# First feature convolution of a graph network: f16 part products in place of fp32 weight products

**Profile.** One profiled execution on the slowest core, in us unless ns is written; L12 is line 12 of the kernel. 1 busy time (PEld: TensorE's weight loads), 2 busy tenths in 40 slices (PEclk: granted clock), 3 DMA queues, 4 the chain that ended last, 5 costly groups with the idle time before them and its releaser, 6 DMA issues.

```text
span 1750.5 us, 30063 instructions
## 1 busy us (share of the span) xinstructions
PE 1456.3 (83%) x8781; PEld 924.3 (53%) x8781; DVE 1108.5 (63%) x3298; ACT 574.6 (33%) x956; POOL 937.1 (54%) x1273
## 2 busy tenths in 40 slices
PE   5999999977899679969778979946988888888874
PEld 3555555456445275547656767633554444444443
DVE  5999999843534525652332372446988888787876
ACT  1444444321211101101001063214655555555551
POOL 0322222477777777767770000047777777777770
PEclk9999999978899889967669788977999999999997
DMA  4211111210111250111000000036333333333340
GB/s 107 63 59 58 58 58 58 63 12 2 35 42 42 71 135 21 31 46 23 2 3 2 1 1 22 1 75 84 94 90 88 87 89 87 88 86 89 86 102 14
DMA packets 127184, 95.12 MB, mean 54 GB/s; under 512 B 54454, under 2 KB 112851, under 8 KB 126995
## 3 DMA queue, kind: packets, MB, share of 16 engines
q1 hardware_dynamic: 97858, 69.58, 14.2%
q0 software_dynamic: 27648, 24.55, 7.4%
q10 hardware_dynamic: 1608, 0.06, 0.1%
HBM read 72.98 MB, written 21.13 MB: 54 GB/s over the span
## 4 chain that ended last, share of the span: by engine, by line
PE 46%; POOL 21%; DVE 13%; issue 10%; DMA 4%; ACT 3%; POOLq 2%; DVEq 0%; ACTq 0%; SPq 0%
POOL adj L578 20%; PE ps L1501 18%; PE ps L1553 6%; DVE H L677 5%; PE ps L1396 3%; PE ps L1699 2%; PE ps L1595 2%; PE ps L1679 2%; PE ps L1527 2%; PE ps L1402 2%; PE ps L1609 2%; PE ps L1425 2%; POOLq L522 2%; DVE H L678 1%; ACT adj L1312 1%
## 5 line engine op out<-in xcount | busy, mean ns | idle before, releaser
L1699 PE MATMUL ps<-adj 128*128 128x392 f16 x2496 | 438.1, 333 | 82.5 <-DVE adj L1101 82.5
L555 POOL DMA_INDIRECT zst<-in_node_type,zix x416 | 415.2, 998 | 156.8 <-issue 131.1
L578 POOL DMA_INDIRECT adj<-hv_nodes,H x416 | 407.1, 979 | 131.7 <-issue 125.6
L1699 PEld LDWEIGHTS ps<-adj 128*128 128x128 f16 x2496 | 238.0, 99 | 254.2 <-DVE adj L1101 83.8
L1501 PE MATMUL ps<-adj,H 128*96 128x384 f16 (+3 forms) x1800 | 323.7, 343 | 48.7 <-ACT H L1249 48.7
L1501 PEld LDWEIGHTS ps<-adj,H 128*96 128x96 f16 (+1 forms) x1800 | 207.8, 117 | 158.8 <-issue 59.3
L677 DVE TENSOR_SCALAR H<-dinv_q,big 128x400 f16<-128x400 f16 x784 | 199.6, 314 | 28.2 <-PE ps L1396 27.8
L1396 PE MATMUL ps<-H 128*128 128x400 f16 x784 | 163.0, 340 | 21.5 <-DVE H L678 20.4
L524 POOL COPY big<-big 128x12 f32 x196 | 31.2, 197 | 224.5 <-DVE H L678 179.7
L1396 PEld LDWEIGHTS ps<-H 128*128 128x128 f16 x784 | 81.3, 117 | 106.3 <-issue 60.6
L1192 ACT ACTIVATE adj<-ps 128x400 f32 (+1 forms) x196 | 98.7, 504 | 114.0 <-PE ps L1396 110.3
(11 more groups left out here) (305 smaller groups left out, 1964.2 us busy)
## 6 DMA issues: line engine op xcount, KB each, us to landing
adj<-type_src_rows SPq DMA_DIRECT2D x104, 119.0 KB
adj<-gate_edges SPq DMA_DIRECT2D x104, 96.0 KB
S<-in_edge_attr SPq DMA_DIRECT2D x104, 80.0 KB
zst<-in_node_type,zix POOLq DMA_INDIRECT x416
adj<-hv_nodes,H POOLq DMA_INDIRECT x416
S<-relu SPq DMA_DIRECT2D x24, 216.0 KB
gate_edges<-big SPq DMA_DIRECT2D x26, 192.0 KB
gate_edges<-S SPq DMA_DIRECT2D x26, 192.0 KB, 2.0
```

Source lines behind the costliest of these rows:

```text
L555: g.indirect_dma_start(out=zst[:, j % 2, k:k + 1], out_offset=None, in_=d["node_type"][:, None], in_offset=bass.IndirectOffsetOnAxis(ap=zi ...
L578: g.indirect_dma_start(out=lh[:, b % LB, k, :], out_offset=None, in_=HV_d, in_offset=bass.IndirectOffsetOnAxis(ap=ldst[:, c:c + 1], axis=0 ...
L1699: ins = mm(ps[:, 2 * g_ + c, 0:SH], mst[:, par, k, 2 * FW * g_:2 * FW * (g_ + 1), :].rearrange("p m a -> p (m a)"), ohn[:, par, k, c * SH: ...
```

**Timings so far.**

| what | value |
|---|---|
| median of three runs | 1747.04 us |
| profiled execution, its time / its span | 1752.3 us / 1750.5 us |
| TensorE busy (matmul), mean granted clock | 1456.3 us (83%), 0.914 |
| VectorE busy / ScalarE busy / GpSimd busy | 1108.5 / 574.6 / 937.1 us |
| chain that ended last, by engine | TensorE 46%, GpSimd 21%, VectorE 13% |
| of the chain: aggregation (L1501) / feature products (L1553) | 18% / 6% |

**Task.**

```python
def gcn_conv(x, W, b, src, dst, n):
    h = x @ W
    ...
    norm = dinv[s] * dinv[d]
    out = jax.ops.segment_sum(h[s] * norm[:, None], d, num_segments=n)
    return out + b
...
h = relu(batchnorm(gcn_conv(h, W_in, b_in, src, dst, n), g_in, be_in))
te1 = relu(t @ Wt1 + bt1)
h = batchnorm(relu(gcn_conv(h, Wc1, bc1, src, dst, n) + te1), g1, be1)   # 144 -> 432
te2 = relu(t @ Wt2 + bt2)
h = batchnorm(relu(gcn_conv(h, Wc2, bc2, src, dst, n) + te2), g2, be2)   # 432 -> 144
return relu(batchnorm(gcn_conv(h, W_out, b_out, src, dst, n), g_out, be_out))
```

**Change tried.** The high and low rows are grouped so that one group of 128 rows holds only high parts and the next only the matching low parts. ScalarE copies the high group out of PSUM (times 4096) into `S`, VectorE adds the low group, scales by `dinv_q`, and splits the fp32 sum into two f16 parts `x16` and `y16`; the third group is split as well. The weights are brought into `big` after the aggregation's operands have been written, and VectorE makes f16 parts of them. Each output block is six f16 matmuls (three over 128 rows, three over 32) in place of three fp32 ones. The third group's weight rows and the order of `H` follow: the high and the low value of a feature lie side by side. Eight of the out_degree reductions stay beside convolution 1 (two to a quarter), sixteen go beside convolution 2 (four to a quarter); before it was three and three to a quarter.

```diff
+        H144 = H[:, :].rearrange("p (t g f h) -> p t g h f", g=1, f=C3, h=2)
...
+        w_in, w_rest = big[:, 0:C9], big[:, C9:2 * C9]
+        w16 = wreg[:, :].bitcast(F16).rearrange("p (b f) -> p b f", f=C9)
+        x16, y16 = (S[:, 1, k:k + SW // 2].bitcast(F16) for k in (0, SW // 2))
...
+            sp.wait_ge(s["h_ready"], 2 * NPART)
+            sp.dma_start(w_in, d["Wc1"][0:P, :]).then_inc(s["w1_in"], 16)
+            for j in range(0, P, 32):
+                for h in range(2):
+                    sp.dma_start(w_rest[j + h:j + 32:2, :], d["Wc1"][P:C3, :]).then_inc(s["w1_in"], 16)
...
+            def merged_conv(rows, m):
+                for q in range(4):
...
+                    v.tensor_tensor(tc_, ps[:, bank:bank + 2, 0:hw], tc_, ALU.add).then_inc(s["spmm_evac"], 1)
+                    dve.wait_ge(s["spmm_evac"], u + 1)
+                    step(v.tensor_tensor(t_, t_, dinv_q[:, 0:wq_], ALU.mult))
...
+                    step(v.tensor_scalar(x16[:, 0:wq_], t_, 1.0 / LOW, None, ALU.mult))
+                    v.scalar_tensor_tensor(y16[:, 0:wq_], x16[:, 0:wq_], -LOW, t_, ALU.mult, ALU.add)
+                    dve.wait_ge(s["third_done"], q // 2 + 1)
...
+                    ins.then_inc(s["third_evac"], 1)
+                    out_degree(2 * q)
+                    out_degree(2 * q + 1)
+                    if q:
+                        stats_of(1, q - 1, rows, m)
+                stats_of(1, 3, rows, m)
...
-                        out_degree(12 * (i - 1) + 3 * q + gi)
+                        out_degree(8 + 4 * q + gi)
...
-                    out_degree(12 * (i - 1) + 3 * q + 2)
+                    out_degree(8 + 4 * q + 2)
+                    out_degree(8 + 4 * q + 3)
...
+            def high_unit(q):
...
+                a.activation(S[:, 0, 0:QW[q]].rearrange("p (c w) -> p c w", c=2), ps[:, bank:bank + 2, 0:hw], ACT.Copy, scale=LOW).then_inc(s["spmm_evac"], 1)
...
+                        lhs = hview[:, t, 0, gi, 0:P] if i == 1 else hview[:, t, :, :, :].rearrange("p g h f -> p (g h f)")[:, m0:m1]
...
+                            mm(to, wv[:, 0, f0:f1], x16[:, c0:c1], start=True, stop=False)
+                            mm(to, wv[:, 1, f0:f1], x16[:, c0:c1], start=False, stop=False)
+                            mm(to, wv[:, 2, f0:f1], y16[:, c0:c1], start=False, stop=False)
+                            own = slice(r0, r0 + 32)
+                            mm(to, wv[own, 3, f0:f1], x16r[own, 0:hw], start=False, stop=False)
+                            mm(to, wv[own, 4, f0:f1], x16r[own, 0:hw], start=False, stop=False)
+                            ins = mm(to, wv[own, 5, f0:f1], y16r[own, 0:hw], start=False, stop=True)
```

More of the change, by code:

```diff
@@ L41 @@
 LOW = 4096.0
+WUP = 64.0
 WIN = 16
@@ L262, in build @@
         row_src = sq[:, 0:1].bitcast(I32)
+        w_first, w_small, w_high = (cols[:, k:k + 1] for k in (28, 30, 29))
+        w_in, w_rest = big[:, 0:C9], big[:, C9:2 * C9]
+        w16 = wreg[:, :].bitcast(F16).rearrange("p (b f) -> p b f", f=C9)
+        x16, y16 = (S[:, 1, k:k + SW // 2].bitcast(F16) for k in (0, SW // 2))
+        x16r, y16r = (S[:, 2, k:k + SW // 4].bitcast(F16) for k in (0, SW // 4))
+        rest_f = S[:, 2, SW // 2:SW]
         merge_new, merge16 = wreg[:, 704:784], wreg[:, 1152:1232]
@@ L859, in _ @@
             v.tensor_scalar(merge_new[:, 64:80], iota16[:, 0:16], row_f, half16, ALU.is_equal, ALU.mult).then_inc(s["merge_ready"], 1)
+            dve.wait_ge(s["merge_ready"], 1)
+            step(v.tensor_scalar(row_i, row_src, 1, None, ALU.bitwise_and))
+            step(v.tensor_copy(w_high, row_i))
+            step(v.tensor_scalar(w_high, w_high, -1.0, 1.0, ALU.mult, ALU.add))
+            step(v.tensor_scalar(w_first, w_high, WUP - 1.0 / WUP, 1.0 / WUP, ALU.mult, ALU.add))
+            step(v.tensor_scalar(w_small, w_high, 1.0 / WUP, None, ALU.mult))
             for par in range(2):
@@ L868, in _ @@
             bn_nodes(0, bigC3, C3, wreg[:, 2 * C3:3 * C3], wreg[:, 3 * C3:4 * C3])
-            split(bigC3, H3, dinv, relu=True)
-            dve.wait_ge(s["w1_in"], 256)
-            v.tensor_scalar(wreg[:, :], wreg[:, :], half16, None, ALU.mult).then_inc(s["w1_ready"], 1)
+            split(bigC3, H144, dinv, relu=True)
+            dve.wait_ge(s["w1_in"], 144)
+            v.tensor_scalar(w16[:, 2, :], w_in, 1.0 / WUP, None, ALU.mult)
+            v.tensor_scalar(w16[:, 5, :], w_rest, w_small, None, ALU.mult)
@@ L873, in out_degree @@
+            v.tensor_scalar(w16[:, 0, :], w_in, WUP, None, ALU.mult)
+            step(v.tensor_scalar(w16[:, 3, :], w_rest, w_first, None, ALU.mult))
+            v.scalar_tensor_tensor(w16[:, 1, :], w_in, WUP, w16[:, 0, :], ALU.mult, ALU.subtract)
+            step(v.scalar_tensor_tensor(w16[:, 4, :], w_rest, WUP, w16[:, 3, :], ALU.mult, ALU.subtract))
+            v.tensor_scalar(w16[:, 4, :], w16[:, 4, :], w_high, None, ALU.mult).then_inc(s["w1_ready"], 1)
             def out_degree(t):
                 v.tensor_reduce(rtot[:, t:t + 1], adj[:, t, :], AX, ALU.add)
+            def merged_conv(rows, m):
+                for q in range(4):
+                    hw, wq_ = QW[q] // 2, QW[q]
+                    u = UNIT0[1] + 2 * q + 1
+                    bank = 2 * (u % 2)
+                    t_ = S[:, 0, 0:wq_]
+                    dve.wait_ge(s["spmm_evac"], u)
+                    dve.wait_ge(s["spmm_done"], u + 1)
+                    dve.wait_ge(s["dinv_in"], 16 * (q + 1))
+                    tc_ = t_.rearrange("p (c w) -> p c w", c=2)
+                    v.tensor_tensor(tc_, ps[:, bank:bank + 2, 0:hw], tc_, ALU.add).then_inc(s["spmm_evac"], 1)
+                    dve.wait_ge(s["spmm_evac"], u + 1)
+                    step(v.tensor_tensor(t_, t_, dinv_q[:, 0:wq_], ALU.mult))
+                    if q:
+                        quarter_used(dve, 1, q - 1)
+                    step(v.tensor_scalar(x16[:, 0:wq_], t_, 1.0 / LOW, None, ALU.mult))
+                    v.scalar_tensor_tensor(y16[:, 0:wq_], x16[:, 0:wq_], -LOW, t_, ALU.mult, ALU.add)
+                    dve.wait_ge(s["third_done"], q // 2 + 1)
+                    r2 = [third_rows(q, c)[0] for c in range(2)]
+                    for c, r0 in enumerate(r2):
+                        ins = v.scalar_tensor_tensor(rest_f[r0:r0 + 32, 0:hw], ps[r0:r0 + 32, 7, 0:hw], LOW, dinv_q[r0:r0 + 32, c * hw:c * hw + hw],
+                                                     ALU.mult, ALU.mult)
+                    step(ins)
+                    for r0 in r2:
+                        ins = v.tensor_scalar(x16r[r0:r0 + 32, 0:hw], rest_f[r0:r0 + 32, 0:hw], 1.0 / LOW, None, ALU.mult)
+                    step(ins)
+                    for r0 in r2:
+                        ins = v.scalar_tensor_tensor(y16r[r0:r0 + 32, 0:hw], x16r[r0:r0 + 32, 0:hw], -LOW, rest_f[r0:r0 + 32, 0:hw], ALU.mult, ALU.add)
+                    ins.then_inc(s["third_evac"], 1)
+                    out_degree(2 * q)
+                    out_degree(2 * q + 1)
+                    if q:
+                        stats_of(1, q - 1, rows, m)
+                stats_of(1, 3, rows, m)
@@ L938, in fold @@
                 dve.wait_ge(s["cv_evac"], NT * i)
-            feature_conv(1, R2, M2)
+            merged_conv(R2, M2)
             fold(1, R2, M2, C3, col("g1", R2), col("be1", R2), "w2_in")
@@ L943, in _ @@
             step(v.memset(wreg[:, 720:720 + 432], 0.0))
-            dve.wait_ge(s["w1_in"], 272)
+            dve.wait_ge(s["w1_in"], 160)
             for gi in range(2):
@@ L1268, in bn_square @@
                 sqrt_served(val.shape[2])
+            def high_unit(q):
+                u, hw = UNIT0[1] + 2 * q, QW[q] // 2
+                bank = 2 * (u % 2)
+                act.wait_ge(s["spmm_done"], u + 1)
+                if q:
+                    act.wait_ge(s["third_evac"], q)
+                a.activation(S[:, 0, 0:QW[q]].rearrange("p (c w) -> p c w", c=2), ps[:, bank:bank + 2, 0:hw], ACT.Copy, scale=LOW).then_inc(s["spmm_evac"], 1)
             def relu_blocks(i, rows, m, bias):
+                if i == 1:
+                    high_unit(0)
                 for q in range(4):
                     hw = QW[q] // 2
+                    if i == 1 and q < 3:
+                        high_unit(q + 1)
                     if q or i > 1:
@@ L1280, in relu_blocks @@
                             a.activation(rst[0:rows, mi, c * hw:(c + 1) * hw], ps[0:rows, 4 + k % 3, 0:hw], ACT.Relu,
-                                         bias=bias[0:rows, mi:mi + 1]).then_inc(s["fe_evac"], 1)
+                                         bias=bias[0:rows, mi:mi + 1], scale=1.0 / WUP if i == 1 else 1.0).then_inc(s["fe_evac"], 1)
             sqrt_served(NT)
@@ L1287, in _ @@
             bn_square(0, bigC3, HfC3)
-            split(bigC3, H3)
+            split(bigC3, H144)
             act.wait_ge(s["bias_ready"], 1)
@@ L1500, in spmm @@
                     for c in range(2):
```

(22 more changed lines are left out.)

**Predicted.** TensorE was taken to bound convolution 1, with VectorE's order becoming the limit after the change. A gain of 24 us less 4 for restarts and 4 for convolution 2 left 16 us: 1731 us predicted, range 1718 to 1748.

**Outcome.** The edit cost 0.59% of the run time.

The changed kernel takes 1756.82 us (median of 16 runs, 1750.32 to 1762.90) against 1747.64 us for the kernel before (16 runs). The ratio is 1.0059, with a 95% interval of 1.0048 to 1.0071: slower by about 10 us. The profiled execution took 1758.74 us, its span 1757.0 us.

The account below looks back on a forecast made before the run.

Parts of the forecast that it names:

- 43 us less TensorE work: Convolution 1: with 48 f16 matmuls a quarter at 0.164 us, four feature products fall from 76 to some 33 us.
- VectorE's order becomes the limit: Convolution 1: VectorE's 17 us before ScalarE's ReLU stalls TensorE about 7, 3, 8 us at q = 1, 2, 3; 24 gained.
- Restarts at a reduced clock cost perhaps 4 us: Convolution 1: TensorE restarts at a reduced clock after idle stretches, costing perhaps 4 us.
- Convolution 2 loses about 4 us: Convolution 2: one more 3.4 us reduction to a quarter ahead of its statistics costs about 4 us.
- Strided weights might load at half speed: Aggregation: weights at every second f16 element load at half speed, 400 matmuls at 0.16 us more, ending near 1793 us.
- 16 to gain: Whole kernel: predicted net gain, 24 - 4 - 4 = 16 us.

**Why the prediction was wrong.**

The main cause: in the changed kernel VectorE does two out_degree reductions (6.75 us) before the statistics of the quarter before (3.77 us). ScalarE may not write the next ReLU until these are done, so TensorE, now through with three blocks in 3.7 us, waits, and its granted clock falls from 1.00 to 0.50. The f16 products that follow never get it back: a block takes 2.27 us in place of 1.25, and the aggregations behind are slower too. Kept at 1.00 through the same waits, by useless matmuls that filled them, the first convolution took 142.0 us in place of 162.8: the lower clock cost 20.8 us, where the forecast had 4. With the statistics moved ahead of the reductions in the first convolution, and nothing else, the kernel took 1726.35 us, a ratio of 0.9902 to the kernel before, in place of 1.0059.

- **43 us less TensorE work.** The forecast took 0.164 us for each of the 48 matmuls, 8 us to a product. An undisturbed product took 9.9 us: a block of six is 1.25 us, with 0.20 to 0.26 us between starts where 128 rows change to 32 and back. The four products would come to about 3 x 9.9 + 8 x 1.32 = 40 us, so 36 us and not 43 were to be had. (1.32 us is the block of 416 columns at full clock, from the starts of ScalarE's evictions in the changed kernel with its waits filled.)
- **VectorE's order becomes the limit.** Right, and the forecast counted the waits well: 6.19, 1.84 and 3.78 us inside the products of q = 1, 2 and 3, against 7, 3 and 8, and the third was 7.17 us with the clock held at 1.00. What it left out is VectorE's added passes ahead of the last product: the gap there grew from 5.70 to 7.19 us.
- **Restarts at a reduced clock cost perhaps 4 us.** This is the step that failed. It was sized from the last fp32 product, which lost its clock in a 5.7 us gap and had it back 3.6 us later. The f16 products kept 0.50 to their end: five blocks at 2.27 in place of 1.25 us, twice, is 10 us; eight blocks at 2.42 in place of 1.32 us is 9 us; and the two aggregations behind them took 10.78 and 11.45 us in place of 8.30 and 8.96, 5 us. That sums to 24 us. Filling the waits brought back 20.8 us of them: in the last product the three blocks before the wait are slower by 3.3 us, but TensorE would have spent these waiting for VectorE.
- **Convolution 2 loses about 4 us.** Right in kind, too small: 7.7 us. Beside the wait, 2.50 us, the lower clock behind it cost about 3.4 us: the block after it took 2.9 us in place of 1.4, and the aggregation 10.31 us in place of 8.30. The rows of the changed kernel:

```profile
713.48 2.92 PE L1631 MATMUL ps<-S,wreg 128*72 128x384 f32 x4 [2.50 <-ACT big L1348]
716.33 10.31 PE L1570 MATMUL ps<-adj,H 128*128 128x384 f16 x50
```

Another 1.35 us lie in this convolution's first aggregation, 19.27 us in place of 17.92. It begins at a clock of 0.50, and in the six traces it took 17.92 to 19.28 us (18.09 in two kernels that have the moved reductions too), so this part need not come from the change. The kernel before with the moved reductions alone became slower by a ratio of 1.0066, and with the statistics first in both convolutions the kernel gained another 5.9 us over the reorder in the first.

- **Strided weights might load at half speed.** They did not: 16.42 us for 100 matmuls before and after.

Two of the forecast's sums are slightly off and change nothing: 43 less 7, 3 and 8 is 25 and not 24, and 400 times 0.16 us on top of 1731 gives 1795 and not 1793.

So the 36 us were eaten in convolution 1 by about 12 us of waits, 24 us of clock and 1.5 us of a longer gap, and convolution 2 added 7.7 us of loss. In the forecast's own form that is 36 - 12 - 24 - 1.5 - 7.7 = -9 us, where it had 16 to gain and the medians say 9.2 lost.

The Trainium skill bears on this in "TensorE: Matmul & The Clock Gate", section "What's actually happening": the lower clock is the default and activity of TensorE releases it. The traces agree in that the clock fell in the waits inside the products of q = 1 and q = 2 (1.00 before them, 0.50 behind) and that fillers held it at 1.00. They do not show the release in the f16 products: with the statistics first, the last one ran 19.3 us without a gap at 0.50.

Whether closing the gap ahead of the last product would alone give back what it costs was not tried: the fillers closed it together with the other waits. With the statistics first, the last product takes 19.3 us, against 8 x 1.32 = 10.6 us at full clock.

**What to carry to other kernels.**

When an engine's work is halved, list what the engines behind it do between two hand-overs, and put whatever frees a buffer ahead of work that nobody waits for: here moving 3.8 us of statistics before 6.7 us of reductions turned a loss of 0.6% into a gain of 1.0%. Price an idle stretch of TensorE by the work that follows at the lower clock, not by its own length: 6.2 us of waiting cost another 5 us in the product and 2.5 us in the aggregation behind. Work that is moved out of a stage has a place where it lands; the same reduction that was free beside the long products of the first convolution (18.3 us) was not free beside the short ones of the second (5.8 us).

**What the runs showed of the hardware.**

Two kinds of matmuls take a lowered clock differently, which I had not expected. The windows of the kernel before, for its last fp32 product, which follows a gap of 5.70 us:

```profile
581.40:585.00 3.60, 3.54 (x5) 1.47 (x6) 3.60 (x2) 0.00 (x0) 2.85 (x3) 0.51 0.02 0
585.00:602.80 17.80, 17.78 (x44) 6.09 (x42) 7.52 (x15) 4.14 (x7) 11.42 (x13) 1.00 0.03 2
```

It is back at 1.00 after 3.6 us, while the f16 product of the same columns, in the changed kernel with the statistics first, stayed at 0.50 for 19.3 us. In the changed kernel only the 128-row aggregation after the products of q = 1 and 2 got the clock back (0.76 as the mean of its stretch at q = 1). At a clock of 1.00, though, the f16 product holds it, for 9.9 us. The time that an fp32 product needs is not fixed: the last one of convolution 2 in the kernel before, after the same gap of 5.70 us, still stood at 0.50 after 8 us (756.6 to 764.6) and took 10.68 us, and with the statistics first in both convolutions it took 7.66 us. The two kinds differ in type and in their share of 32-row matmuls (a half in f16, a third in fp32); no run here separates the two, so why only the fp32 products were released stays open.

The reductions run at one rate: 3136 f16 elements in 3.41 us, 0.92 elements per ns. The Trainium skill, "VectorE: DVE Perf Modes", section "The perf-mode tier table (the rule you actually need)", says that tensor_reduce has only the 1x mode; the trace agrees as far as it goes: an fp32 tensor_tensor of 3600 elements in the kernel before took 3.91 us, the same 0.92 per ns, so the reduction drew no speed from its half-width elements.
